# Cross attention with the maximum subtracted on GpSimd, exponentials over four heads and the division moved to the output

### What is the reference?

```
# layer 0 ("project"): x and context are projected; layer 1 ("plain"): they are split into heads as they are
scores = einsum('bhqd,bhkd->bhqk', Q, K) * scale        # 0.25 in layer 0, 1/16 in layer 1
scores = where(mask == 0, -1e9, scores)
attn   = softmax(scores, axis=-1)
o      = einsum('bhqk,bhkd->bhqd', attn, V)             # heads side by side: 256 channels
x      = x + o @ w_out (+ bias in layer 1)
```

### What does the change do?

Both cross attentions get a function of their own, cross_phase. VectorE still writes the masked, negated scores and their row minimum. GpSimd then subtracts the minimum, four heads in one instruction (step B), and ScalarE makes the exponential of four heads in one instruction, without a bias and without row sums. What is transposed and multiplied with the values is not scaled. TensorE makes the row sums as well: V has a second set of matmuls, in which a block of ones stands where the values stood, so the sums land beside the output in the same PSUM bank, one for each output channel. In O, VectorE takes the reciprocal of the 128x256 sums and multiplies the output with it; ScalarE and VectorE split the product. T is now one group after E and V two. In layer 0 ScalarE takes the evictions of QP, KP and VP from VectorE, in layer 1 the four of LNT.

```diff
+def cross_phase(nc, tag, kind, x_in, x_out, ctx_in, mask_in, ident, w, qmask):
...
+        for g in range(4):
+            ago = [(u, g - k) if g >= k else (o, g - k + 4) for k in range(3)]
+            live = [prev or g >= k for k in range(3)]
+            steps.append(("B", u, g))
+            if live[1]:
+                steps.append(("T", *ago[1], 0))
+            if live[2]:
+                steps.append(("V", *ago[2]))
+            steps.append(("E", u, g, 0))
+            if prev and g in (0, 2):
+                steps.append(("WO", g // 2, True))
+            if g == 0 and nxt:
+                steps += [("LN1", o), ("LDC", o)]
+            steps += f[g][0]
+            if live[1]:
+                steps.append(("T", *ago[1], 1))
+            steps += f[g][1]
+            if live[2] and ago[2][1] % 2:
+                steps.append(("O", *ago[2]))
+            steps.append(("E", u, g, 1))
+            if g == 0 and nxt:
+                steps.append(("LN2", o))
+            if g < 3:
+                steps.append(("S", u, g + 1))
+            elif nxt:
+                steps += [("UNIT", o), ("S", o, 0)]
+            steps += f[g][2]
+        return steps
+
+    def drain(u):
+        return [("T", u, 3, 0), ("V", u, 2), ("WO", 0, False), ("T", u, 3, 1), ("V", u, 3), ("O", u, 3), ("WO", 1, False)]
+
...
+        ones = sb("ones", [P, PER * PER, HD])
...
+                    elif k == "B":
+                        g = s[2]
+                        for half in range(2):
+                            wait(pool, s_less, wk.count("B", -1, GH) + 4 * half + 4)
+                            hs = half_heads(half)
+                            nc.gpsimd.tensor_tensor(prob[g][:, hs, :], prob[g][:, hs, :], nmax[g][:, hs].unsqueeze(2).to_broadcast([P, 4, P]),
+                                                    ALU.subtract).then_inc(s_sub, 1)
+                        if g % 2 and not project:
+                            b = g // 2
+                            wait(pool, s_xres[b], 16 * (wk.half("WO", b) + 1))
+                            nc.gpsimd.tensor_tensor(xres[b][:, :], xres[b][:, :], w["bout"][:, :], ALU.add).then_inc(s_xb[b], 1)
...
+                    elif k == "T":
+                        g, half = s[2], s[3]
+                        wait(pe, s_exp, wk.count("T", 1))
+                        wait(pe, s_ptc, wk.count("T", 1 - npt))
+                        for i, h in enumerate(order[4 * half:4 * half + 4]):
+                            mm = nc.tensor.transpose(t_ps[half % npt][:, P * i:P * i + P], prob[g][:, h, :], ident)
+                        mm.then_inc(s_pt, 1)
+                    elif k == "V":
+                        u, g = s[1], s[2]
+                        wait(pe, s_ptc, wk.count("V", 1, 2))
+                        if g % 2 == 0:
+                            wait(pe, s_onorm, wk.count("O"))
+                        if not project:
+                            wait(pe, s_vc, wk.count("VC"))
+                        for col, sums in ((0, False), (OC * P, True)):
+                            for i, h in enumerate(order):
+                                at, e = TILE * (h // PER), h % PER
+                                if sums:
+                                    v = ones[:, PER * e:PER * e + PER, :]
+                                else:
+                                    v = vv[u][:, (HEADS * (g // 2) + GH * (g % 2) + h) // PER, PER * e:PER * e + PER, :]
+                                mm = nc.tensor.matmul(o_ps[at:at + TILE, col + P * (g % 2):col + P * (g % 2) + P], v.rearrange("p x d -> p (x d)"),
+                                                      probT[g % 2][i // 4][:, i % 4, :], start=(e == 0), stop=(e == PER - 1))
...
+                def emit(wk, s):
+                    k = s[0]
+                    if k == "E":
+                        g, half = s[2:]
+                        wait(act, s_sub, wk.count("E", 1))
+                        hs = half_heads(half)
+                        nc.scalar.activation(prob[g][:, hs, :], prob[g][:, hs, :], ACT.Exp, scale=-1.0).then_inc(s_exp, 1)
...
+                    elif k == "O":
+                        wait(act, s_onorm, wk.count("O", 1))
+                        nc.scalar.activation(flat_part(oT, 0), oN[:, :], ACT.Copy).then_inc(s_ohigh, 1)
...
+                    elif k == "CT" or k == "KP":
+                        m = full(wk, act, s)
+                        nc.scalar.activation(kT[s[1]][:, :, :].rearrange("p c t -> p (c t)"), m_ps[m][:, :], ACT.Copy).then_inc(s_mfree[m], 1)
+                    elif k == "QP" or k == "LNT":
+                        m = full(wk, act, s)
+                        for mk in range(4):
+                            ins = nc.scalar.activation(qT[s[1]][:, mk, :, :].rearrange("p c t -> p (c t)"), m_ps[m][:, :], ACT.Copy,
+                                                       scale=qmask[:, mk:mk + 1])
+                        ins.then_inc(s_mfree[m], 1)
+                    elif k == "VP":
+                        m = full(wk, act, s)
+                        nc.scalar.activation(places(vv[s[1]]), m_ps[m][:, :].rearrange("p (a e d) -> p a e d", e=PER, d=HD), ACT.Copy).then_inc(s_mfree[m], 1)
...
+                    elif k == "O":
+                        dve.wait_ge(s_pv, wk.count("V"))
+                        link(wk, nc.vector.reciprocal(sinv[:, :], o_ps[:, OC * P:2 * OC * P]), 1)
+                        nc.vector.tensor_tensor(oN[:, :], o_ps[:, 0:OC * P], sinv[:, :], ALU.mult).then_inc(s_onorm, 1)
+                        dve.wait_ge(s_ohigh, wk.count("O", 1))
+                        nc.vector.tensor_tensor(flat_part(oT, 1), oN[:, :], oT[0][:, :, :].rearrange("p c t -> p (c t)"),
+                                                ALU.subtract).then_inc(s_olow, 1)
...
-            attention_phase(nc, "xattn0", "project", x1, x2, a["ctx_1024"], mask, ident[:, :], xw, None, qmask[:, :])
+            cross_phase(nc, "xattn0", "project", x1, x2, a["ctx_1024"], mask, ident[:, :], xw, qmask[:, :])
...
-            attention_phase(nc, "xattn1", "plain", x4, x5, a["ctx_1024"], mask, ident[:, :], pw, None, qmask[:, :])
+            cross_phase(nc, "xattn1", "plain", x4, x5, a["ctx_1024"], mask, ident[:, :], pw, qmask[:, :])
```

315 lines of the change are left out of this document (added).

### What did one profiled run look like?

How to read it: one execution, slowest core, us unless ns; L and a number is a source line. 1 busy time by engine, 2 the same in 40 slices (tenths; PEclk the granted TensorE clock), 3 DMA queues, 4 the chain that set the end, 5 groups by cost and what they waited for, 6 DMA issues and landing times. The chain is left out here.

```text
span 5457.6 us, 110746 instructions
## 1 busy us (share of the span) xinstructions
PE 4425.2 (81%) x34852; PEld 3751.1 (69%) x34853; DVE 3529.0 (65%) x12704; ACT 2263.1 (41%) x8231; POOL 1623.9 (30%) x1775
## 2 busy tenths in 40 slices
PE   5999999997888875159896775777775999999999
PEld 4888888886777754138884544555554888888887
DVE  4555555554777763686764565666665888787777
ACT  2555555554888861002221111888881111111111
POOL 2322232222555541015542222656552000000000
PEclk9999999998999985559997777989887999999999
DMA  2000000001111112003321111111112000000000
GB/s 69 21 21 21 19 22 20 21 17 32 60 54 59 54 55 98 11 24 89 85 51 43 38 35 41 57 53 54 52 46 63 16 16 9 17 17 9 16 13 8
DMA packets 149030, 205.48 MB, mean 38 GB/s; under 512 B 18144, under 2 KB 122864, under 8 KB 148720
## 3 DMA queue, kind: packets, MB, share of 16 engines
q1 hardware_dynamic: 110416, 110.41, 6.7%
q0 software_dynamic: 38400, 92.31, 6.0%
HBM read 143.95 MB, written 58.72 MB: 37 GB/s over the span
## 5 line engine op out<-in xcount | busy, mean ns | idle before, releaser
L587 ACT ACTIVATE xattn_prob<-xattn_prob,xattn_nmax 128x128 f32<-128x128 f32 x2048 | 793.4, 392 | 115.7 <-DVE xattn_nmax L638 111.1
L638 DVE CUSTOM_DVE_ANT_0 xattn_prob<-xattn_s,xattn_maskadd 128x128 f32<-128x128 f32 x2048 | 451.5, 284 | 204.6 <-PE xattn_s L491 204.5
L439 POOL TENSOR_TENSOR xattn_prob<-xattn_prob,xattn_rinv 128x512 f32<-128x512 f32 x512 | 523.3, 1045 | 130.8 <-DVE xattn_rinv L644 128.9
L1937 ACT ACTIVATE moe_sg<-moe_g 128x512 f32<-128x512 f32 x272 | 162.5, 597 | 924.6 <-PE moe_g L1894 923.9
L498 PE MATMUL xattn_t<-ident,xattn_prob 128*128 128x128 f32 x2048 | 340.1, 291 | 163.0 <-POOL xattn_prob L439 137.0
L587 ACT ACTIVATE attn_prob<-attn_prob,attn_nmax 128x128 f32<-128x128 f32 x1024 | 396.9, 392 | 128.7 <-DVE attn_nmax L638 128.7
L2034 DVE SCALAR_TENSOR_TENSOR moe_acc<-moe_d,moe_comb,moe_acc 128x256 f32<-128x256 f32 x960 | 396.7, 475 | 12.6 <-PE moe_d L1905 12.6
L587 ACT ACTIVATION_READ_ACCUMULATOR xattn_prob<-xattn_prob,xattn_nmax 128x1 f32 x2048 | 390.3, 191 | 0.0
L498 PEld LDWEIGHTS xattn_t<-ident,xattn_prob 128*128 128x128 f32 x2048 | 241.5, 148 | 216.2 <-POOL xattn_prob L439 128.7
L1905 PE MATMUL moe_d<-wdown_high,moe_hT 128*128 128x256 f32 x1088 | 313.0, 288 | 64.9 <-DVE moe_acc L2034 64.9
L439 POOL TENSOR_TENSOR attn_prob<-attn_prob,attn_rinv 128x512 f32<-128x512 f32 x256 | 261.2, 1044 | 323.0 <-DVE attn_rinv L644 322.0
(11 more groups left out here) (328 smaller groups left out, 13210.9 us busy)
## 6 DMA issues: line engine op xcount, KB each, us to landing
xattn_cs<-ctx SPq DMA_DIRECT2D x64, 256.0 KB, 2.7
x_after_xattn<-xattn_xout POOLq DMA_DIRECT2D x128, 128.0 KB, 2.0
expert_w_full<-L_ffn_W SPq DMA_DIRECT2D x16, 1024.0 KB, 6.7
attn_xs<-x SPq DMA_DIRECT2D x32, 256.0 KB, 2.7
attn_xres<-x POOLq DMA_DIRECT2D x64, 128.0 KB, 2.4
x_after_attn<-attn_xout POOLq DMA_DIRECT2D x64, 128.0 KB, 2.0
xattn_xs<-x_after_attn SPq DMA_DIRECT2D x32, 256.0 KB, 3.0
xattn_maskraw<-mask_Bx1xSxS_ik SPq DMA_DIRECT2D x64, 128.0 KB, 2.2
```

The costliest lines, as they stand in the source:

```text
L439: nc.gpsimd.tensor_tensor(prob[g][:, hs, :], prob[g][:, hs, :], rinv[g][:, hs].unsqueeze(2).to_broadcast([P, 4, P]), ALU.mult).then_inc(s_ ...
L587: nc.scalar.activation(prob[g][:, h, :], prob[g][:, h, :], ACT.Exp, scale=-1.0, bias=nmax[g][:, h:h + 1], accum_out=rsum[g][:, h:h + 1]).t ...
L638: nc.vector.tensor_tensor_reduce(out=prob[g][:, h, :], in0=s_ps[g % 2][j][:, P * kk:P * kk + P], in1=add, scale=-scale, scalar=BIG, op0=AL ...
L1937: nc.scalar.activation(sg[j][:, :], gps[j][:, :], ACT.Silu).then_inc(s_sg, 1)
```

### How long did it take before?

| what | value |
|---|---|
| time, median of 3 runs | 5461.76 us (5455.94 to 5466.3) |
| the profiled execution's own time | 5459.21 us |
| its span | 5457.6 us |
| PE, busy | 4425.2 us (81%) |
| PEld, busy | 3751.1 us (69%) |
| DVE, busy | 3529.0 us (65%) |
| ACT, busy | 2263.1 us (41%) |
| POOL, busy | 1623.9 us (30%) |
| mean granted TensorE clock | 0.903 |

### What was expected?

TensorE and ScalarE were taken to bound the first cross attention; in the second TensorE was 73% busy, waiting for GpSimd and the split output. Sum: 5461.8 + 5 (first stage) - 112 (second) = 5355 us, range 5295 to 5420.

### What happened to the run time?

The edit cost 1.1% of the run time.

The kernel became slower: 5519.23 us median (5511.27 to 5523.85, 4 runs), against 5458.85 us (5453.59 to 5466.3) of the kernel before, run beside it. The ratio is 1.0108, with a 95% interval of 1.009 to 1.0126. The forecast was 5355 us.

What follows compares the result with a forecast made beforehand.

Steps and rivals of the forecast that it cites:

- point of slower: Both cross attentions: reciprocal known only at 8 elements (192 ns); if 256 take over 2 us, VectorE gains some 5 us a unit.
- TensorE and ScalarE bound layer 0: First cross attention before the change: a unit takes 21.05 us, TensorE busy 89% and ScalarE 87%, so both bound it.
- 0.8 us of gaps: First cross attention: TensorE's gaps, at best 0.8 us a unit, beside its work of 20.3 us.
- GpSimd keeps its two passes, but before the exponential: Both cross attentions: GpSimd keeps two 1.05 us passes a group, now ahead of ScalarE's exponential.
- TensorE gains 1.6 us a unit: Both cross attentions: the sums add 0.38 us of loads a group to TensorE, so 1.6 us a unit.
- The evictions bring ScalarE a stall of up to 1 us: First cross attention: query evictions moved in front of the transposes' copies on ScalarE bring a new stall, up to 1 us.
- Layer 1 gains 3.5 us a unit: Second cross attention: a unit falls from 22.3 to 18.8 us, 3.5 us less, 112 us in all.
- The waits that were to go: Second cross attention: TensorE's waits for GpSimd's scaled probabilities (107.3 of 660 us) and for the split output (35.8).
- the 1.7 us of remaining gaps: Second cross attention: gaps of 1.7 us a unit, added to TensorE's 17.9 us less about 0.8 for the clock.
- the slower case: With the long reciprocal and ScalarE stall, first stage loses 2 us a unit, second wins 1: 5495 us; slower's chance 0.08.

### Why was the prediction wrong?

**The main cause: the reciprocal on VectorE.** The division was moved to the output as a reciprocal of 128x256 sums, twice a unit, at 1753 ns each, ahead of the next group's minima (the masked scores with their row minimum) in VectorE's order. The prediction's sum had no term for it; its point of slower named it, at over 2 us, and put it at a small chance with 5495 us. With a copy of 420 ns in its place and nothing else altered the kernel took 5425.19 us instead of 5519.23. The change lost 60 us against the kernel before; the reciprocal's excess over a copy cost 94. Those 94 are also 57% of the 164 us by which the forecast of 5355 us was missed; with the copy the kernel is still 70 us above it, most of that in layer 1, where the stage then gains 49 us (2028.4 us from the last output of layer 0 to its own, against 2077.5) and 112 were forecast.

**"TensorE and ScalarE bound layer 0."** Right for the kernel before. The step that failed is the next one: the new unit was summed from TensorE's work (20.3 us) plus 0.8 us of gaps, as though VectorE, with its evictions gone, had dropped out. The work was right, 20.4 us; the gaps were 3.1 us (79.8 of 600 us), nearly all waits for VectorE's split of the normalised, transposed x (44.0 us) and for ScalarE's evictions (30.8). VectorE's work had not been added up: the copies out of PSUM (evictions) of queries, keys and values that left it had taken 4.33 us a unit, the reciprocals and products that came took 4.36. All in all it was busy 16.1 us a unit after the change and 16.5 before. It was busy only 68% (409 of 600 us), but its list is in order, and five of its other steps wait for ScalarE, GpSimd or TensorE, 166 us of 600 in all. Its minima, which had waited 98 us of 600 for scores before the change, waited 9 after it, and the scores waited for them. As far as the runs show, the unit is set by a ring through VectorE's list, GpSimd's subtraction and ScalarE's copies, and not one busy engine. A unit took 23.59 us, forecast 21.2; with the copy it took 21.73, so 1.87 of the 2.4 us missed are the reciprocal. About half a us remains. No run moved the reciprocal behind the minima, or took it of fewer elements, so its length and its place in the order aren't told apart.

**"GpSimd keeps its two passes, but before the exponential."** The passes kept their length (1042 ns), and the prediction charged nothing for the place. Without the subtraction the kernel took 5473.64 us, 46 us less. The exponentials stand ahead of other copies on ScalarE, so the copy that the query projection needs came late: TensorE's wait there fell from 44.0 to 13.3 us of 600. That is a second cost, almost all in layer 0. It can't be added to the reciprocal's, since the two were not removed together, and it is the price of the passes as a whole, since no run moved them elsewhere.

**"TensorE gains 1.6 us a unit."** This is its work for the row sums, matmuls with a block of ones. It gained 1.8 (18.6 to 20.4 us in layer 0; the loads of the weights alone are 0.46 us a group). That cost next to nothing: without the sums the kernel took 5517.84 us, though at a lower granted clock.

**"The evictions bring ScalarE a stall of up to 1 us."** These are the copies out of PSUM that ScalarE took over from VectorE. There is a stall of TensorE behind them, 30.8 us of 600 or 1.2 us a unit, but with the copy alone it shrank to 6.1 us: it was late work passed on, not the evictions. Putting them back on VectorE cost 97 us (5616.66 us), so this part of the change helped.

**"Layer 1 gains 3.5 us a unit."** It gained 0.77 (22.19 to 21.42, forecast 18.8) in the stretch read, and 16 us over the stage, forecast 112. The waits that were to go did go, and the clock rose from 0.89 to 0.96 as forecast. TensorE's work came out at 16.8 us a unit, forecast 17.1. The term that failed is the 1.7 us of remaining gaps, which was taken and not read from any row: it measured 4.6, of which 2.1 for the values that GpSimd spreads late, 1.0 for evictions on ScalarE, 0.8 for the PSUM bank that the output addition frees and 0.5 for the divided output. The reciprocal accounts for 0.95 us of the miss. The wait for the values looked like the rest; letting V wait for its own unit's values only made the kernel slower, 5549.69 us, at a clock of 0.86 in place of 0.96. VectorE's minima still wait for scores in this layer, 59.3 us of 500 after 62.0 before, so what holds layer 0 isn't the whole of it here. The remaining 1.7 us a unit, with the copy in, are not explained, and no run here shows which chain sets that layer.

**The time of the slower case.** It was put at 5495 us, 2 us a unit lost in layer 0 and 1 won in layer 1, for a reciprocal of over 2 us. Measured were 1.75 us, 2.48 lost and 0.77 won. So the mechanism was right and near in size; the chance of 0.08 was not. The prediction rested the whole direction on an instruction whose only row had 8 elements.

The Trainium skill bears on this in "VectorE: DVE Perf Modes", section "First, the fixed hardware budget": the reciprocal is an iterative divide there, with a repeat count of 8, where an addition needs one slice. It gives no duration. The trace agrees that it is much dearer than a copy of the same size: 4.2 times (1753 to 420 ns, whole instructions).

### What carries over to other kernels?

Cost every new instruction at its own element count; a row of 8 elements tells little but the fixed part. Division on the output costs few instructions, but if the sums come out of a matmul with ones, each sum is inverted once for every channel of its head: 128x256 elements here in place of two times 128x8. Add up the work that a change brings to every engine, also to one that it seems to relieve: VectorE lost 4.33 us a unit and got 4.36. When the busiest engine is relieved, ask who waited for whom before, and read all waits of an engine and not one row: at 68% busy VectorE's list was on the path of layer 0, since 0.70 to 0.75 us of every us taken off it or put on it came out in the unit's time. In this kernel work on TensorE, which was not on that path, cost next to nothing (the sums), and a wait taken from it gave nothing back.

### What was not expected of the hardware?

VectorE's reciprocal took 192 ns for 128x8 from SBUF and 1753 ns for 128x256 from PSUM, 6.3 ns for each element between them; the copy of 128x256 from PSUM took 420 ns in all.

ScalarE's exponential over 128x512 took 635 ns, against 392 ns for 128x128 with a bias and a row sum, which needed a further read of 191 ns: four heads in one instruction cost 1.6 times one head.

With one wait of TensorE removed its mean granted clock in layer 1 was 0.86 in place of 0.96 and the kernel 30 us slower, while the idle time it took away came back at another place of the unit, 2.5 us for 2.1. What decided the clock is open.
